# Attention keys in one compact tile, with score products sliced to 32 rows

## What was changed

The keys, high and low part, become one tile each of 128 partitions without planes, and `pick` loses its dimension of key heads. Every score and shift product reads only the 32 partitions of its key head from both operands. The zero fills, the four copies and the four subtractions that placed each key head in its plane become one instruction each or go. The mask products keep all 128 rows.

```diff
--- before.py
+++ after.py
@@ -1626,8 +1626,8 @@
 
         ex = there(1, F32, RING_E, REP * P)
         pr = there(1, F32, RING_P, REP * P)
-        kh_, kl_ = (there(0, F16, 2, KV, T) for _ in range(2))
-        pick = there(0, BF16, KV, REP, P)
+        kh_, kl_ = (there(0, F16, 2, T) for _ in range(2))
+        pick = there(0, BF16, REP, P)
         rec = sb("rec", [P, 2, REP * P])
         o = sb("o", [P, 2, REP * P])
         ohi = sb("ohi", [P, 2, REP, P], F16)
@@ -1655,7 +1655,6 @@
         norm_vec = Steps(sem("norm_vector_steps"), ["mv", "rstd", "out"])
         norm_sca = Steps(sem("norm_scalar_steps"), ["std"])
         ready, passed = sem("constants_ready"), k.vector_waits
-        cleared = sem("constants_cleared")
         ps = k.ps
         at = [0]
         w = []
@@ -1678,13 +1677,7 @@
                 s.start(pool)
             nc.gpsimd.memset(top[:, :, :, :], 0.0)
             nc.gpsimd.memset(v1_[:, :, :, :, D:V1], 1.0)
-            nc.gpsimd.memset(pick, 0.0).then_inc(cleared, 1)
-            for g in range(KV):
-                pool.wait_ge(cleared, g + 1)
-                nc.gpsimd.tensor_copy(pick[slot(g), g, :, :],
-                                      k.att_const[slot(g), 1 + 2 * P:].rearrange("p (r n) -> p r n", r=REP))\
-                    .then_inc(cleared, 1)
-            pool.wait_ge(cleared, KV + 1)
+            nc.gpsimd.tensor_copy(pick, k.att_const[:, 1 + 2 * P:].rearrange("p (r n) -> p r n", r=REP))
             nc.gpsimd.tensor_copy(cst[:, :], k.att_const[:, 1:1 + 2 * P]).then_inc(ready, 1)
 
             def phase_a(n):
@@ -1773,8 +1766,8 @@
                     nc.tensor.matmul(out[:, :, nk - P:nk], eye, mask.unsqueeze(1).broadcast_to([P, heads, P]),
                                      start=True, stop=False, skip_group_check=True)
                     for r in range(heads):
-                        last = nc.tensor.matmul(out[:, r, :], q[:, r0 + r, t * P:(t + 1) * P],
-                                                kh[:, g, 0:nk], start=False, stop=r == heads - 1,
+                        last = nc.tensor.matmul(out[:, r, :], q[slot(g), r0 + r, t * P:(t + 1) * P],
+                                                kh[slot(g), 0:nk], start=False, stop=r == heads - 1,
                                                 skip_group_check=True)
                     last.then_inc(a_pen.sem, 1)
 
@@ -1815,12 +1808,12 @@
                             out = ps[:, 3 + v % 2, :]
                             for e in range(2):
                                 nc.tensor.matmul(out.rearrange("p (r n) -> p r n", r=REP),
-                                                 keys[e][:, g, kt * P:(kt + 1) * P],
-                                                 q[:, :, t * P:(t + 1) * P],
+                                                 keys[e][slot(g), kt * P:(kt + 1) * P],
+                                                 q[slot(g), :, t * P:(t + 1) * P],
                                                  start=e == 0, stop=False, skip_group_check=True)
                             for r in range(REP):
-                                last = nc.tensor.matmul(out[:, r * P:(r + 1) * P], pick[:, g, r, :],
-                                                        shift_[:, par, t * P:(t + 1) * P], start=False,
+                                last = nc.tensor.matmul(out[:, r * P:(r + 1) * P], pick[slot(g), r, :],
+                                                        shift_[slot(g), par, t * P:(t + 1) * P], start=False,
                                                         stop=r == REP - 1, skip_group_check=True)
                             last.then_inc(scores.sem, 1)
                         if v == 0 and s > 0:
@@ -1847,9 +1840,7 @@
                         .then_inc(a_sca.sem, 1)
                 elif step == "qkv":
                     wait(act, a_pen, n, "kv")
-                    for g in range(KV):
-                        last = nc.scalar.activation(kh_[slot(g), par, g, :], ps[slot(g), 0, 0:T], ACT.Copy)
-                    last.then_inc(a_sca.sem, 1)
+                    nc.scalar.activation(kh_[:, par, :], ps[:, 0, 0:T], ACT.Copy).then_inc(a_sca.sem, 1)
                     nc.scalar.activation(v1_[:, par, :, :, 0:D],
                                          ps[:, 0, T:T + 2 * KV * D].rearrange("p (t g d) -> p t g d", t=2, g=KV),
                                          ACT.Copy).then_inc(a_sca.sem, 1)
@@ -1902,13 +1893,9 @@
         def _(dve):
             for s in (a_vec, *div, c_vec, norm_vec):
                 s.start(dve)
-            for t in (kh_, kl_):
-                last = nc.vector.memset(t, 0.0)
-            last.then_inc(ready, 1)
-            dve.wait_ge(ready, 2)
-
+            dve.wait_ge(ready, 1)
             nc.vector.memset(ps[:, 6:8, :], 1.0).then_inc(ready, 1)
-            hold(dve, ready, 3, passed)
+            hold(dve, ready, 2, passed)
 
             def phase_a(step, n, par):
                 if step == "x":
@@ -1918,10 +1905,8 @@
                         .then_inc(a_vec.sem, 1)
                 elif step == "qkv":
                     wait(dve, a_sca, n, "v")
-                    for g in range(KV):
-                        last = nc.vector.tensor_tensor(kl_[slot(g), par, g, :], ps[slot(g), 0, 0:T],
-                                                       kh_[slot(g), par, g, :], ALU.subtract)
-                    last.then_inc(a_vec.sem, 1)
+                    nc.vector.tensor_tensor(kl_[:, par, :], ps[:, 0, 0:T], kh_[:, par, :], ALU.subtract)\
+                        .then_inc(a_vec.sem, 1)
                     for b in range(2):
                         wait(dve, a_sca, n, f"qhi{b}")
                         nc.vector.scalar_tensor_tensor(
```

## What the kernel has to compute

```python
B, S, Hd = x.shape                      # 16, 256, 256
D = Hd // H                             # 16
rep = H // G                            # 4 query heads on each key head
q = (x @ Wq.T).reshape(B, S, G, rep, D)
k = (x @ Wk.T).reshape(B, S, G, D)
v = (x @ Wv.T).reshape(B, S, G, D)
scores = jnp.einsum('bqgrd,bkgd->bgrqk', q, k) * scale + bias   # bias: ALiBi and causal
attn = jax.nn.softmax(scores, axis=-1)
o = jnp.einsum('bgrqk,bkgd->bqgrd', attn, v).reshape(B, S, Hd)
return o @ Wo.T
```

## Where the time went without the edit

| | |
|---|---|
| median of 3 runs | 1986.36 us (1982.67 to 1989.55) |
| span of the profiled execution | 1986.9 us |
| busy over the span: TensorE, weight loads | 1496.8 us, 981.3 us |
| busy over the span: VectorE, ScalarE, GpSimd | 1294.0 us, 790.9 us, 782.9 us |
| products of L1776 (row maxima), first to last start | 1235.2 to 1682.6 us |
| products of L1817 (scores), first to last start | 1245.0 to 1685.6 us |

### Profiler output for the unedited kernel

The page is one execution under the profiler, slowest core; times in us unless marked ns, Lnnn a source line. Parts: engine busy times, 40 slices in busy tenths (PEclk is TensorE's granted clock), DMA queues, the critical chain, the costliest instruction groups (busy, mean ns, idle before and its releaser), DMA issues. The chain is left out here.

```text
span 1986.9 us, 38132 instructions
## 1 busy us (share of the span) xinstructions
PE 1496.8 (75%) x10883; PEld 981.3 (49%) x10885; DVE 1294.0 (65%) x2556; ACT 790.9 (40%) x1585; POOL 782.9 (39%) x754
## 2 busy tenths in 40 slices
PE   3466544439999689988888702888888888699998
PEld 1223221327777466655666601555555555366565
DVE  4999999375555344435666345788878888445554
ACT  3434343214444344444555201444444444244343
POOL 1565656205555311114331473565656566100000
PEclk9777877559999899999999855999999999799999
DMA  6222333002222244435444430000000000000000
GB/s 206 84 84 91 99 125 103 13 3 73 78 77 73 90 119 122 122 109 147 142 139 129 154 91 24 2 1 2 1 0 0 1 1 1 1 11 22 11 21 21
DMA packets 92745, 128.93 MB, mean 65 GB/s; under 512 B 12416, under 2 KB 72704, under 8 KB 92288
## 3 DMA queue, kind: packets, MB, share of 16 engines
q1 hardware_dynamic: 80384, 94.37, 15.1%
q0 software_dynamic: 12288, 33.57, 5.4%
HBM read 63.67 MB, written 64.23 MB: 64 GB/s over the span
## 5 line engine op out<-in xcount | busy, mean ns | idle before, releaser
L1711 POOL TENSOR_TENSOR moe_lo<-moe_lo,moe_hi 128x512 f32<-128x512 f32 x192 | 240.7, 1267 | 140.3 <-ACT moe_lo L1888 139.6
L1888 ACT ACTIVATE moe_lo<-ps 128x512 f32<-128x512 f32 x192 | 114.1, 595 | 157.8 <-PE ps L1822 155.7
L1935 DVE TENSOR_REDUCE at_top<-ps 128x2 f32<-128x512 f32 (+1 forms) x204 | 131.1, 684 | 68.5 <-PE ps L1776 66.4
L949 POOL DMA_INDIRECT slots<-sh_split,sh_slot x128 | 124.6, 974 | 103.9 <-DMA slots<-sh_split,sh_slot 52.7
L1817 PE MATMUL ps<-at_q,moe_hi 128*128 128x512 f16 x384 | 116.3, 385 | 7.6 <-issue 5.7
L1954 DVE RECIPROCAL at_rec<-at_rec 128x256 f32<-128x256 f32 x68 | 116.6, 1736 | 1.2
L109 PE MATMUL ps<-tm_xhi,l_hi 128*128 128x512 f16 x192 | 80.4, 419 | 42.8 <-POOL tm_xlo L289 42.8
L109 PE MATMUL ps<-ff_xhi,l_hi 128*128 128x512 f16 x256 | 98.0, 383 | 2.4 <-DVE ff_xlo L2177 2.4
L110 PE MATMUL ps<-ff_xhi,l_lo 128*128 128x512 f16 x256 | 98.0, 383 | 0.0
L111 PE MATMUL ps<-ff_xlo,l_hi 128*128 128x512 f16 x256 | 98.0, 383 | 0.0
L2083 POOL COPY ff_xc<-x 128x1024 f32 x9 | 10.3, 1140 | 219.7 <-PE ps L2096 210.4
(11 more groups left out here) (326 smaller groups left out, 4889.3 us busy)
## 6 DMA issues: line engine op xcount, KB each, us to landing
slots<-x SPq DMA_DIRECT2D x80, 256.0 KB, 3.0
tm_wraw<-in_moe SPq DMA_DIRECT2D x64, 186.0 KB, 2.4
even_xs<-slots SPq DMA_DIRECT2D x85, 128.0 KB, 2.1
odd_xs<-slots SPq DMA_DIRECT2D x85, 128.0 KB, 2.3
results<-even_y SPq DMA_DIRECT2D x80, 128.0 KB, 1.7
results<-odd_y SPq DMA_DIRECT2D x80, 128.0 KB, 1.7
x<-in_x SPq DMA_DIRECT2D x4, 1024.0 KB, 11.3
out<-x SPq DMA_DIRECT2D x8, 512.0 KB, 2.9
```

Of the source, the lines that this page charges most:

```text
L949: nc.gpsimd.indirect_dma_start(k.d_slots[c], bass.IndirectOffsetOnAxis(slot[:, u, j:j + 1], 0), split[:, u, :], None).then_inc(scattered[c ...
L1711: nc.gpsimd.tensor_tensor(pr[:, v % RING_P, :], ex[:, v % RING_E, :], bias[:, g, t - kt, :, :].rearrange("p r n -> p (r n)"), ALU.mult)\
L1888: nc.scalar.activation(ex[:, v % RING_E, :], ps[:, 3 + v % 2, :], ACT.Exp, scale=SCALE)\
L1935: nc.vector.tensor_reduce(top[:, t, g, r0:r0 + heads], ps[:, 1 + u % 2, :].rearrange("p (r n) -> p r n", r=heads), AX_X, ALU.max).then_inc ...
```

## Timing with the edit

The kernel now needs 6.0% more time.

The changed kernel takes 2099.13 us against 1984.51 us in the same comparison, a ratio of 1.0595 with a 95% interval of 1.0541 to 1.0649; its four runs lie between 2093.96 and 2121.42 us. The profiled execution spans 2100.8 us. The network stage behind attention starts its first product at 1830.2 us instead of 1715.8 us, 114 us later, and ends as long after that as before; the loss lies in attention.

What follows compares the result with a forecast made beforehand. TensorE and VectorE together were taken to bound attention. 1986 + 53 (changes of tiling) - 23 (key copies and subtractions) - 2 (casts at the start) = 2014; with some loss hidden in waits, 2006 us, range 1955 to 2065.

Steps and rivals of the forecast that it cites:

- The direction: Whole kernel: slower at a chance of 0.54, faster 0.34, same 0.12.
- Savings: Attention's key copies on ScalarE and subtractions on VectorE, four become one each: 1.4 us per sequence, about 23 us over 16.
- the start: At the start of attention, three of four casts go, saving about 2 us.
- No column saved on TensorE: Attention's sliced products on TensorE stream as many columns as before, so no column is saved.
- Changes of tiling: TensorE in attention, switching between 128-row and 32-row products: some 33 per sequence, about 0.1 us each, 53 us over 16.
- The clock: TensorE in attention: granted clock full in the profile before; a lower one got no term in the sum.
- a tail outside its range: TensorE in attention: a lower granted clock under quarter-filled products, beyond the range, with no size or chance given.

## Review

### Why the prediction was wrong in size, and right in direction by luck

The main cause of the slowdown is the granted clock of TensorE. When score, shift and row-maximum products all use 32 of the 128 rows, TensorE runs at 1.2 GHz for about 56% of a stretch of attention (mean granted clock 0.72, against 0.98 before), and TensorE is what attention waits for. With the same products over 64 rows (two key heads summed), at the same places and with the same changes of tiling, the clock was 0.96 and the kernel took 1985.46 us instead of 2099.13 us. This puts 114 us on the clock, to some 10 us, as the runs of the changed kernel spread from 2093.96 to 2121.42 us. With a second copy of the full-array mask product added to the changed kernel, pure extra work, the clock rose to 0.93 and the time fell to 2015.83 us.

The forecast was 2006 us, between 1955 and 2065 us, and the kernel took 2099.13 us. The direction came true by luck. A slower kernel was forecast because the changes of tiling, the switches of the array between products over all rows and products over 32, would outweigh the savings. In the run with 64 rows, where the clock held, the two cancelled: 1985.46 us against 1987.23 us for the kernel before. As far as 64-row products stand for the 32-row ones, the change without the loss of the clock would have come out the same, and what made it slower is the term that the sum left out.

- **Savings** were forecast at 25 us: three of four key copies and subtractions per sequence (16 times 1.4 us, which is 22 us and not the 23 us of the forecast), and 2 us of casts at the start. With the compact keys and every product over all 128 rows, the kernel took 1961.11 us, 26 us less than the kernel before. The total was right; the start gave more than its term, 4.0 us, because the zero fill of `pick` (1.81 us) and its wait went too: from GpSimd's first instruction of the stage to its first copy of `x` took 1.4 us instead of 5.4 us.
- **No column saved on TensorE.** Right: a score product of 512 columns takes 0.38 us (median) both over 32 rows and over 128.
- **Changes of tiling** were forecast at 53 us, 33 per sequence at 0.1 us, with some of it hidden in waits. The price of one was right: with only the row-maximum products sliced, the step from one score unit (the score and shift products of one key head's block) to the next, with two row-maximum units (a mask product and the products for one maximum) and four changes between, took 1.73 us instead of 1.31 us, 0.105 us each. Their sum was oversized by a factor of two: with 64 rows, where the clock held, all of them together cost 24 us (1985.46 - 1961.11). Part came back in a way that the prediction did not see: where a row-maximum unit and the next score unit lie in different 32-row groups, their products overlap. In the changed kernel they start 0.01 us apart (1324.71 and 1324.72 us), and at the full clock the step with four changes takes 1.52 us, not 1.73 us.
- **The clock** is the step that failed. The prediction carried the full clock of the kernel before through its sum and left a lower clock under quarter-filled products to a tail outside its range, without a price or a chance. The runs put 114 us on it, and with that the other terms make the measured time: 1987 - 26 + 24 + 114 = 2099 us. (The terms are differences between successive runs, so that they add up proves nothing by itself.)

What the profile before could have warned of: TensorE had little slack in attention (70.58 of 80 us busy at the full clock), so any loss of clock would be paid at once. Nothing in that profile showed whether quarter-filled products keep the clock, so the tail needed a chance and a price: at half the clock, a stage of 440 us (first to last score product) with TensorE busy for some 85% of it (326.40 of 380 us) could have lost up to about 370 us (an estimate, 0.85 x 440), and a small chance of that moves the upper bound.

The Trainium skill, TensorE: Matmul & The Clock Gate, Part 1, says that the gate follows how busy the engine has been recently. Read as the busy share of the profile, that does not agree with these runs: TensorE was busier after the change (360.20 of 380 us) than before (326.40) and had the lower clock. The measurement decides: here a busy engine did not protect the clock, and fuller products did.

Still open is how the clock weighs rows. Over the same 380 us, slicing only the score and shift products left a mean clock of 0.92, slicing only the row maxima 0.97, and slicing both 0.72. These runs show that the two together lose it for more than half of the stretch and that 64 rows or added full products bring most of it back; they don't show by what rule. Part of the 114 us could also be a difference of 32-row from 64-row products other than the clock, but at the full clock both take the same 1.52 us for the same step.

### What to carry to other kernels

Slicing a product to fewer rows saved no time on TensorE by itself here, cost about 0.1 us at each change of tiling, and lost the clock for more than half of the stage's time once score, shift and row-maximum products were all thin. Zero rows that fill the array, as in the kernel before, were the cheaper form. Keep the savings of a compact layout apart from the slicing: here they point in opposite directions, 26 us faster and 138 us slower. When TensorE looks busier after a change but completes fewer products in a stretch of the same length, read the granted clock first.

### What the runs showed of the hardware

- Added work can make a kernel faster: a repeated full-array product raised the mean granted clock from 0.72 to 0.93 and took 83 us off.
- The effect is far from additive. Against compact keys without slices (1961.11 us), slicing the row maxima alone cost 32 us and slicing score and shift products alone 31 us, but both together cost 138 us.
- Products in different row groups run at the same time. The Trainium skill, TensorEngine Tiling (Array Packing), Key Properties, says that different tiles can work in parallel; the trace agrees, with two products of different key heads starting 0.01 us apart, where two products of 512 columns over all 128 rows start about 0.21 us apart.
